# First q and k quarter in plain fp32, cross v weights in three fp32r parts, layer 1 residuals summed in PSUM, new engine orders

## The chip, the cores and the metric

The kernel runs on the 8 cores of one Trainium2 chip. A chip has two dies of four cores. Each core works alone on its own 128 tokens; no data passes between cores. The time is device microseconds of the slowest core, and the number compared is the median of several runs.

## What is computed

Two transformer layers, each of them self attention, cross attention to a context, and a feed-forward part, every one behind a layer norm and with a residual sum. The shapes are x (4, 256, 128) and context (4, 256, 96). Layer 0 has 16 heads of 64 and a gated feed-forward; layer 1 has 16 heads of 8, biases, and a plain one.

```python
h = _layernorm(x, ln1_g, ln1_b);  x = x + _attention(h, h, sa_wq, sa_wk, sa_wv, sa_wo, sa_bo)
h = _layernorm(x, ln2_g, ln2_b);  x = x + _attention(h, context, ca_wq, ca_wk, ca_wv, ca_wo, ca_bo)
h = _layernorm(x, ln3_g, ln3_b);  x = x + gated_gelu_ff(h)          # layer 0, 512 hidden
# layer 1: the same three steps with heads of 8, its biases, and gelu(h @ w1 + b1) @ w2 + b2
```

## The kernel before, in words

Each core holds one of the four sequences, its own 128 tokens first. Layer 0's self attention is computed for all 256 tokens (two tiles of 128), since layer 1 needs keys and values of all of them; layer 1's attention is computed for the core's own 128 tokens only.

Every engine walks a list of tasks that is written out by hand in `ORDER` (lines 65 to 101). A task is a kind, a unit and an index: `q01` is kind q, unit 0, index 1. Units 0 and 1 are the self attention of layer 0 for the two token tiles, 2 and 3 its cross attention, 4 and 5 self and cross attention of layer 1. The class `Counts` works out from the lists which semaphore value each wait needs and which of two PSUM banks (`side_bank`) a task takes; a task that takes a bank waits until its last user there is read out (`side`, `release_of`). Scores have three banks, transposed probabilities two, the product of probabilities and v one. Nothing is reordered at run time, so an early task whose input is late holds everything behind it on its engine.

The kinds that matter here:

- `warm`: a 128x128 product of ones that keeps TensorE (PE) busy; its result is never read (L532).
- `stat`, `z`, `ln`: layer norm. VectorE (DVE) takes statistics of the residual `X` (L883 to L887), GpSimd (POOL) takes the power -0.5 (L472), DVE normalises into `z` (L890), PE transposes (L538), DVE applies gain and bias (L896). For unit 0 it also makes a high and a low fp32r part (L901, L903).
- `wsplit0j`: quarter j of layer 0's q and k weights arrives in fp32; ScalarE (ACT) rounds it to a high part (L779), and DVE or POOL makes the low part (L872, L487).
- `q0j`, `k0j`: quarter j of q or k for all 256 tokens, each as two outputs of three fp32r products (high by high, high by low, low by high; L520 to L522). ACT copies the high part of the result (L787), DVE subtracts to get the low part (L909), and that frees the bank.
- `v1i`: cross attention's v. Index i is a token tile (i mod 2) and a half of the 1024 columns (i // 2). It is one fp32 product of 512 columns (L607), and ACT copies it out (L807). `v0i` is the same for self attention; its weights come by a DMA of 512 KB (L451).
- `SP`, `S`, `N`, `T`, `PV`, `o`: scores (L641, L654), their maximum and exponential (L925, L822), normalisation, transposition (L672), product with v (L700, L705), and output projection, whose four tasks sum in one PSUM bank (L725).
- `R`: in layer 1 the reciprocal of the row sums, spread and transposed to scale the output.
- `add`: DVE adds the sum of `o` to `X` (L964); POOL had added the bias row to `X` before (`x_bias`, L484).
- `scale`: DVE scales layer 1's q weights once (L979); `gate`, `up`, `down` are the feed-forward (L752, L764, L851, L986).

The split helper and the residual step before the change read:

```python
def split_product(o, w_h, w_l, a_h, a_l):
    mm(o, w_h, a_h, start=True, stop=False)
    mm(o, w_h, a_l, start=False, stop=False)
    return mm(o, w_l, a_h, start=False, stop=True)
...
tt_op(X[:, tt, :], side_bank[counts.bank["o", u, 0]][:, 0:D], X[:, tt, :], ALU.add).then_inc(x_ready, 1)
```

Of the kernel before, what the change touches and what calls it, by code (L numbers as in the profile page):

```python
# [70 lines left out]
        PV11 SP20 o10 T16 PV12 SP21 T17 q21 T20 o11 o12 T21 PV13 SP22 o13 T23 PV20 SP23 T22 ln11 v13 q30 T24 PV21 SP30 T25 o20  # L71
        T26 q31 SP31 PV22 T27 T30 o21 SP32 PV23 T31 T32 SP33 PV30 T33 o22 T34 o23 T35 PV31 T36 T37 PV32 o30 ln20 PV33 o31 o32
# [8 lines left out]
        S05 v03 T02 PV00 S06 T03 k10 T04 k11 S07 S10 PV01 k12 T05 T06 S11 PV02 S12 k13 T07 S13 PV03 T10 S14 T11 v10 S15 T12  # L81
        S16 T13 PV10 q20 S17 T14 v11 T15 PV11 S20 PV12 T16 S21 T17 S22 q21 T20 S23 PV13 T21 S24 S25 PV20 T23 T22 S26 q30 T24
        v13 S27 S30 T25 PV21 q31 S31 T26 S32 T27 PV22 S33 T30 S34 PV23 T31 S35 T32 S36 PV30 T33 S37 T34 T35 PV31 T37 T36 PV32
        PV33 gate00 gate01 k51 q41 q40 k40 k42 k43 k41 S40 S41 k50 S42 S43 T40 v41 S44 T41 v40 T42 R40 S45 S46 S47 R41 T46 R42
        T47 R43 v50 q50 q51 S50 S51 S52 T50 S53 S54 R50 S55 T53 S56 S57 R51 R52 T57 R53 up10 up11
    """,
    "dve": """
        stat01 stat00 z00 z01 ln00 ln01 wsplit00 wsplit01 k00 q00 q01 k01 S00 S01 N00 ctx10 S02 N01 q02 k02 wsplit10 S03 q03
        N02 S04 S05 k03 N03 N04 S06 S07 N05 N06 wsplit11 S10 k10 k11 N07 N10 S11 k12 S12 N11 N12 S13 k13 S14 N13 S15 add00
        stat10 S16 z10 N14 ln10 N15 S17 N16 q20 N17 S20 S21 N20 S22 S23 N21 N22 q21 N23 S24 add10 S25 stat11 N24 z11 S26 ln11  # L90
        S27 N25 q30 N26 S30 S31 N27 N30 S32 q31 S33 N31 N32 S34 S35 N33 N34 S36 scale11 N35 S37 N36 add20 N37 stat20 z20 ln20
        add30 stat21 z21 up00 scale10 ln21 down00 stat30 up01 z30 down01 stat31 ln30 z31 k51 ln31 q40 k40 k42 q41 S40 k43 S41
# [39 lines left out]
def signals_of(task):  # L132
# [133 lines left out]
def build(nc, x_in, ctx_in, wqk_sa, wq_ca, wk_ca, wv0_sa, wv0_ca, wo0, w1_0, w2_0,  # L266
# [791 lines left out]
```

## Time and profile before

| | us |
|---|---|
| median of 3 runs | 146.97 |
| lowest and highest of them | 146.81, 147.62 |
| the profiled execution, its own time | 147.38 |
| its span on the slowest core (core 0) | 145.4 |
| spans of all cores | 143.1 to 145.4 |
| busy on core 0: PE, ACT, DVE, POOL | 131.8, 104.6, 100.6, 17.5 |

The profiled execution's own time is 1.98 us more than the span of its slowest core, and 0.41 us above the median of the runs. A span runs from a core's first instruction to its last. Busy times count each instruction until its result is out; since instructions of an engine overlap, an engine that shows 100% busy isn't always at its peak rate. The spacing of the starts is the better measure of rate.

### The profile page before, as it was taken

To read this page: it belongs to the slowest core of one execution; us is meant where nothing else is said; L and a number is where in the kernel's file an instruction comes from. 1 tells how busy PE (TensorE), PEld (TensorE's weight loads), DVE (VectorE), ACT (ScalarE), POOL (GpSimd) and SP (SyncE) were. 2 spreads that over 40 slices of the span, in tenths; PEclk is the share of its full clock that TensorE was granted. 3 is DMA by queue.
4 is the path that set the end of the run, shared out by engine and by line. 5 is a ranking of instruction groups with operands and counts; after the bars stand their busy time and mean duration, and the time that the engine had idled before them with its cause. 6 is when DMAs were issued, how large, how long until landed. Compare 5 with 4: busy or idle time off the path is not lost.

```text
span 145.4 us, 3657 instructions; the slowest of 8 cores (143.1 to 145.4 us)
## 1 busy us (share of the span) xinstructions
PE 131.8 (91%) x1262; PEld 109.8 (75%) x1262; DVE 100.6 (69%) x287; ACT 104.6 (72%) x326; POOL 17.5 (12%) x38
## 2 busy tenths in 40 slices
PE   7899999999999999999999998977999956899773
PEld 7799477799978789878888888955787755766562
DVE  1455789899787968896899716777797443888420
ACT  3037789989978989787999864478899614798430
POOL 3403310000005000040000111210031020001110
PEclk9999999999999999999999999999999999999985
DMA  3799999960000000000000000000000000000000
GB/s 62 179 286 311 216 361 300 387 240 9 0 5 0 0 5 0 0 7 0 0 5 0 2 5 0 0 0 2 5 0 0 5 0 0 0 5 2 2 5 18
DMA packets 4018, 8.81 MB, mean 61 GB/s; under 512 B 832, under 2 KB 1568, under 8 KB 3872
## 3 DMA queue, kind: packets, MB, share of 16 engines
q1 hardware_dynamic: 3456, 7.82, 18.1%
q10 hardware_dynamic: 432, 0.36, 1.0%
q0 software_dynamic: 112, 0.39, 1.0%
q8 instruction: 11, 0.18, 0.5%
q14 instruction: 7, 0.06, 0.1%
HBM read 8.50 MB, written 0.07 MB: 59 GB/s over the span
## 4 chain that ended last, share of the span: by engine, by line
PE 68%; DMA 9%; issue 7%; ACT 5%; DVE 5%; SPq 2%; POOL 1%; ACTq 0%; DVEq 0%; POOLq 0%
PE bank L672 15%; PE bank L700 11%; PE bank L641 9%; DMA wv_sa_s<-in_wv_sa 9%; PE bank L725 6%; PE bank L607 4%; PE bank L764 3%; ACT probs L822 3%; PE bank L572 2%; PE bank L705 2%; PE bank L654 2%; PE bank L752 2%; PE bank L532 2%; PE bank L520 2%; PE bank L596 1%
## 5 line engine op out<-in xcount | busy, mean ns | idle before, releaser
L822 ACT ACTIVATE probs<-bank,neg_max 128x256 f32<-128x256 f32 x96 | 45.1, 497 | 5.0 <-DVE neg_max L925 5.0
L925 DVE TENSOR_REDUCE neg_max<-bank 128x2 f32<-128x512 f32 x48 | 31.9, 684 | 7.3 <-PE bank L654 3.6
L672 PE MATMUL bank<-ident,probs 128*128 128x128 f32 x192 | 27.8, 278 | 0.4 <-ACT probsT L834 0.3
L834 ACT ACTIVATE probsT<-bank 128x512 f32<-128x512 f32 x40 | 24.4, 619 | 2.2 <-PE bank L672 2.2
L672 PEld LDWEIGHTS bank<-ident,probs 128*128 128x128 f32 x192 | 21.2, 141 | 4.2 <-issue 3.3
L822 ACT ACTIVATION_READ_ACCUMULATOR probs<-bank,neg_max 128x1 f32 x96 | 22.0, 230 | 0.0
L933 DVE TENSOR_SCALAR probs<-probs,rd 128x256 f32<-128x256 f32 x64 | 19.9, 353 | 1.1
L532 PE MATMUL bank<-ones 128*128 128x128 f32 x114 | 16.9, 296 | 1.1 <-DVE ones L865 1.1
L700 PE MATMUL bank<-probsT,v 128*64 128x128 f32 x256 | 17.5, 279 | 0.0
L532 PEld LDWEIGHTS bank<-ones 128*128 128x128 f32 x114 | 15.3, 208 | 1.3 <-DVE ones L865 1.1
L700 PEld LDWEIGHTS bank<-probsT,v 128*64 128x64 f32 x256 | 13.7, 136 | 2.5 <-issue 1.7
L472 POOL TENSOR_TENSOR rstd<-ve,half_neg 128x1 f32<-128x1 f32 x10 | 5.6, 564 | 80.8 <-DVE ve L887 80.8
L725 PE MATMUL bank<-wo_s,o_un 128*128 128x128 f32 x80 | 12.3, 286 | 0.0
L725 PEld LDWEIGHTS bank<-wo_s,o_un 128*128 128x128 f32 x80 | 10.2, 191 | 1.9 <-issue 1.2
L641 PE MATMUL bank<-k_hi,q_hi 64*128 64x256 f32 x64 | 10.7, 329 | 0.2 <-issue 0.2
L641 PE MATMUL bank<-k_lo,q_hi 64*128 64x256 f32 x64 | 9.0, 278 | 0.0
L641 PEld LDWEIGHTS bank<-k_hi,q_hi 64*128 64x128 f32 x64 | 6.0, 184 | 3.9 <-issue 1.8
L641 PE MATMUL bank<-k_hi,q_lo 64*128 64x256 f32 x64 | 9.0, 276 | 0.0
L840 ACT ACTIVATE o_un<-bank 128x256 f32<-128x256 f32 x16 | 6.5, 407 | 2.4 <-PE bank L700 2.3
L929 DVE RECIPROCAL rd<-den 128x2 f32<-128x2 f32 x32 | 5.1, 160 | 3.6 <-ACT probs L822 3.4
L538 PE MATMUL bank<-ident,z 128*128 128x128 f32 x10 | 2.9, 295 | 4.6 <-DVE z L890 4.3
L909 DVE SCALAR_TENSOR_TENSOR q_lo<-bank,q_hi 128x512 fp32r<-128x512 f32 x8 | 5.5, 688 | 1.9 <-ACT q_hi L787 1.8
(105 smaller groups left out, 219.4 us busy)
## 6 DMA issues: line engine op xcount, KB each, us to landing
wo_s<-in_wo SPq DMA_DIRECT2D x1, 1024.0 KB, 17.2
probsT<-in_wqk_sa SPq DMA_DIRECT2D x3, 256.0 KB, 8.7
wv_sa_s<-in_wv_sa SPq DMA_DIRECT2D x1, 512.0 KB, 12.8
wq_ca_s<-in_wq_ca SPq DMA_DIRECT2D x1, 512.0 KB, 14.4
wo_s<-in_wo SPq DMA_DIRECT2D x1, 512.0 KB, 16.7
vcols<-in_vcols SPq DMA_DIRECT2D x1, 512.0 KB, 18.5
w_0s<-in_w SPq DMA_DIRECT2D x1, 512.0 KB, 18.0
wqk_sa_s<-in_wqk_sa SPq DMA_DIRECT2D x1, 512.0 KB, 17.2
```

What stands on the lines that cost most here:

```text
L472: nc.gpsimd.tensor_tensor(rstd[:, i:i + 1], ve[:, i:i + 1], half_neg[:, 0:1], ALU.pow).then_inc(rstd_ready, 1)
L532: mm(pv_bank[:, 3 * P:4 * P], ones[:, 0:P], ones[:, 0:P], start=True, stop=True)
L607: mm(b[:, :], a, wv0[u][:, half * 512:(half + 1) * 512], start=True, stop=True).then_inc(side_ready, 1)
L641: last = mm(banks_of[half][:, j * S:(j + 1) * S], q_part[cross][rs, t, ts], k_part[cross][rs, t, :], start=(n == 0), stop=(n == 2))
L672: last = nc.tensor.transpose(t_bank[g % 2][:, kb * 256 + j * P:kb * 256 + (j + 1) * P], probs[:, g % 4, j, kb * P:(kb + 1) * P], ident[:, :])
L700: last = mm(pv_bank[HD0 * par:HD0 * (par + 1), j * P:(j + 1) * P], V0[cross][:, kb, h * HD0:(h + 1) * HD0], probsT[:, (g + par) % 4, kb, j ...
L725: last = mm(b[:, 0:D], o_un[:, k, :], w[:, cross, k, :], start=(k == 0), stop=(i == 3 and k == ks[-1]))
L822: last = fn(probs[:, g % 4, j, :], score_bank[score_bank_of(g)][:, j * S:(j + 1) * S], ACT.Exp, bias=neg_max[:, g % 4, j:j + 1], accum_out ...
L834: fn(probsT[:, g % 4, :, :].rearrange("p a b -> p (a b)"), t_bank[g % 2][:, :], ACT.Copy).then_inc(t_copied_act, 1)
L840: fn(o_un[:, 2 * i:2 * i + 2, :].rearrange("p a b -> p (a b)"), pv_bank[:, 0:2 * P], ACT.Copy).then_inc(o_copied, 1)
L925: nc.vector.tensor_reduce(neg_max[:, g % 4, :], scores, AX.X, ALU.max, negate=True).then_inc(max_done, 1)
L933: last = nc.vector.tensor_scalar(probs[:, g % 4, j, :], probs[:, g % 4, j, :], rd[:, g % 4, j:j + 1], None, ALU.mult)
```

## The change

1. `wsplit00` is gone from ACT and DVE. `q00` and `k00` are two plain fp32 products each, taken from the weights as they land and from the unsplit `h32`.
2. `vsplit10` and `vsplit11` are new: ACT rounds a half of cross attention's v weights (96x512) to a high part, DVE makes the low part, both into the place that quarter 0's (unused) and quarter 1's split weights had. `v10`, `v11` and `v13` then are three fp32r products of 512 columns; `v12` stays one fp32 product.
3. In layer 1 the group of `o40` and of `o50` starts with a product of the identity by `X`, so that the bank holds the whole new residual. `stat40` and `stat50` read it from PSUM; `add40` and `add50` become copies from PSUM to `X`, listed behind `stat`; `z` waits for the copy.
4. The four orders are new. 14 of 57 `warm` tasks are gone from PE's.

No DMA is added, removed or moved.

```diff
     "pe": """
-        warm00 warm00 warm00 warm00 warm00 warm00 warm00 warm00 warm00 warm00 warm00 warm00 warm00 ln01 warm00 ln00 warm00
-        warm00 warm00 warm00 warm00 warm00 warm00 warm00 warm00 warm00 warm00 ctx10 warm00 k00 warm00 q00 warm00 warm00 warm00
-        warm00 warm00 q01 k01 SP00 v12 v00 v02 SP01 q02 k02 warm00 T00 T01 q03 v01 SP02 k03 v03 T02 PV00 SP03 T03 k10 k11 T04
-        SP10 PV01 T06 T05 k12 k13 SP11 PV02 T07 o00 o01 o02 T10 SP12 PV03 v10 o03 T12 T11 SP13 PV10 T13 ln10 v11 q20 T14 T15
...
-        o33 gate00 up00 ln21 warm00 warm00 warm00 warm00 down00 gate01 up01 down01 k51 ln30 q41 q40 ln31 k40 k42 k43 SP40 k41
-        warm00 warm00 k50 SP41 T40 T41 vbias00 SP42 v41 vbias01 T42 v40 R40 SP43 T43 PV40 R41 T44 T45 PV41 T46 R42 T47 PV42
-        o40 R43 PV43 o41 o42 o43 warm00 v50 ln40 warm00 warm00 warm00 q50 q51 SP50 warm00 warm00 warm00 warm00 warm00 warm00
-        SP51 warm00 warm00 warm00 T51 T50 SP52 R50 PV50 T52 T53 SP53 T54 R51 T55 R52 PV51 T56 T57 PV52 o50 R53 PV53 o51 o52
-        o53 warm00 warm00 warm00 ln50 warm00 warm00 up10 up11 down10
+        warm00 warm00 warm00 warm00 warm00 warm00 warm00 warm00 warm00 warm00 warm00 warm00 warm00 warm00 warm00 ln00 warm00
+        ln01 warm00 warm00 warm00 warm00 warm00 warm00 ctx10 q00 k00 warm00 v12 k01 q01 SP00 q02 warm00 warm00 warm00 v02 k02
+        SP01 v01 T00 q03 SP02 v00 k03 T01 v03 T02 SP03 PV00 T04 T03 k10 k11 SP10 PV01 T05 T06 o00 SP11 PV02 T07 o01 T10 SP12
+        PV03 T11 o02 o03 k12 T13 SP13 PV10 ln10 v10 T12 q20 q21 T14 T15 PV11 SP20 o10 T17 T16 PV12 SP21 PV13 k13 o11 o12 o13
+        T20 SP22 v11 T21 T22 v13 ln11 SP23 q30 q31 T24 T23 PV20 SP30 T25 o20 T26 PV21 SP31 PV22 T27 T30 o21 SP32 T31 T32 PV23
+        SP33 PV30 T33 o22 T34 o23 T35 PV31 T36 T37 PV32 o30 ln20 PV33 o31 o32 o33 gate00 up00 down00 ln21 gate01 up01 down01
+        k51 ln30 q40 warm00 q41 ln31 k40 k42 warm00 k50 SP40 k43 warm00 k41 T40 SP41 T41 vbias00 SP42 v41 v40 T42 T43 R40 PV40
+        SP43 R41 T44 vbias01 T45 PV41 T46 R42 T47 PV42 R43 o40 PV43 o41 o42 o43 warm00 warm00 ln40 warm00 warm00 warm00 q50
+        q51 SP50 v50 warm00 warm00 warm00 warm00 SP51 warm00 T50 T51 R50 SP52 PV50 T52 T53 R51 SP53 PV51 T54 T55 R52 o50 T56
+        T57 PV52 R53 PV53 o51 o52 o53 warm00 warm00 ln50 warm00 warm00 up10 up11 down10
     """,
     "act": """
-        wsplit00 ctx10 wsplit01 k00 q00 wsplit02 q01 k01 wsplit03 v12 S00 v00 v02 S01 q02 k02 S02 q03 T00 v01 S03 T01 k03 S04
...
-        PV33 gate00 gate01 k51 q41 q40 k40 k42 k43 k41 S40 S41 k50 S42 S43 T40 v41 S44 T41 v40 T42 R40 S45 S46 S47 R41 T46 R42
...
+        ctx10 q00 wsplit01 k00 wsplit02 v12 k01 q01 q02 wsplit03 S00 v02 k02 S01 S02 v01 q03 S03 T00 v00 k03 S04 T01 vsplit10
...
+        T36 PV32 PV33 gate00 gate01 k51 q40 q41 k40 k42 k50 k43 S40 S41 k41 T40 S42 S43 T41 v41 v40 S44 T42 R40 S45 S46 S47
...
     "dve": """
-        stat01 stat00 z00 z01 ln00 ln01 wsplit00 wsplit01 k00 q00 q01 k01 S00 S01 N00 ctx10 S02 N01 q02 k02 wsplit10 S03 q03
...
-        add30 stat21 z21 up00 scale10 ln21 down00 stat30 up01 z30 down01 stat31 ln30 z31 k51 ln31 q40 k40 k42 q41 S40 k43 S41
...
+        stat01 stat00 z01 z00 ln00 ln01 q00 wsplit01 k00 k01 S00 q01 q02 S01 ctx10 N00 S02 k02 N01 S03 q03 S04 N02 S05 k03 N03
+        N04 S06 wsplit10 S07 N05 wsplit11 N06 S10 k10 S11 N07 N10 S12 vsplit10 S13 N11 N12 k11 S14 N13 S15 scale10 add00
...
+        z20 ln20 scale11 add30 stat21 up00 z21 ln21 down00 stat30 up01 z30 down01 stat31 ln30 z31 k51 ln31 q40 k40 k42 S40 k50
...
     """,
...
+WHOLE_V = (("v", 1, 2),)
+V_HOME = {(1, 0): 0, (1, 1): 1}
...
+        def v_parts(u, half):
+
+            return [w[0:(P, DC)[u], V_HOME[u, half], :, :].rearrange("p a b -> p (a b)") for w in (wqk_hi, wqk_lo)]
...
+                            if u == 0 and whole(i):
+
+                                last = mm(b[:, j * S:(j + 1) * S], wqk_f[:, i, which, j * P:(j + 1) * P], h32[:, :], start=True, stop=True)
+                                continue
...
+                        if in_parts(task):
+
+                            pe.wait_ge(v_lo_ready, nth(v_lo_ready, "vsplit", u, half))
...
+                            last = split_product(b[:, :], (h_hi, c_hi)[u][:, ts], (h_lo, c_lo)[u][:, ts],
+                                                 *v_parts(u, half))
...
+                        if layer == 1 and i == 0:
+
+                            pe.wait_ge(x_bias, nth(x_bias, "z", 3 + cross, 0))
+                            mm(b[:, 0:D], ident[:, :], X[:, 0, :], start=True, stop=False)
...
+                        for which in "qk":
+
+                            act.wait_ge(side_ready, nth(side_ready, which, 0, V_HOME[u, i]))
+                        fn(v_parts(u, i)[0], wv0[u][:, i * 512:(i + 1) * 512], ACT.Copy).then_inc(v_hi_ready, 1)
...
+                        tokens = X[:, i, :]
+                        if u >= 4:
+                            tokens = side_bank[counts.bank["o", u, 0]][:, 0:D]
+                        nc.vector.bn_stats(stats[:, i, :], tokens).then_inc(stats_done, 1)
...
+                            nc.vector.tensor_copy(X[:, tt, :], total).then_inc(x_ready, 1)
```

## Rows read from the trace of the kernel before

**Rows 1.** The cores: span and mean granted clock of two of the eight.

```profile
core 0: 145.4 us, clock 0.983
core 6: 145.2 us, clock 0.988
```

**Rows 2.** Core 0, the chain that ended last: start us, us, what.

```profile
4.03 12.75 DMA wv_sa_s<-in_wv_sa
16.93 1.95 PE bank L607 x4
...
20.33 0.12 PE bank L520
...
21.40 0.22 PE bank L532 x2
...
23.21 0.86 PE bank L607 x2
...
87.78 0.30 DVE x_res L964
```

**Rows 3.** Core 0, stretches: length, busy of PE PEld DVE ACT POOL, granted clock.

```profile
17.00:87.00 70.00, 69.84 (x723) 58.19 (x724) 56.34 (x162) 61.36 (x197) 5.05 (x10) 1.00 0.22 73
25.00:35.00 10.00, 10.00 (x102) 8.53 (x103) 9.18 (x26) 9.54 (x34) 0.00 (x0) 1.00 0.67 248
104.00:114.00 10.00, 9.54 (x99) 7.57 (x98) 7.91 (x19) 9.82 (x40) 1.69 (x5) 1.00 0.00 0
```

**Rows 4.** Core 0, timeline of ACT, DVE and PE, 8 to 15 us.

```profile
8.47 0.63 ACT L779 ACTIVATE wqk_sa_hi<-probsT 128x512 fp32r<-128x512 f32 x1 [5.06 <-DMA probsT<-in_wqk_sa]
...
10.99 0.63 ACT L779 ACTIVATE wqk_sa_hi<-probsT 128x512 fp32r<-128x512 f32 x1 [0.79 <-DMA probsT<-in_wqk_sa]
...
11.54 0.58 ACT L787 ACTIVATE k_hi<-bank 128x512 fp32r<-128x512 f32 x1
...
12.27 0.68 DVE L909 SCALAR_TENSOR_TENSOR k_lo<-bank,k_hi 128x512 fp32r<-128x512 f32 x1
...
13.01 0.19 PEld L520 LDWEIGHTS bank<-h_hi,wqk_sa_hi 128*128 128x128 f32 x1 [0.27 <-DVE k_lo L909]
...
14.62 0.38 PE L641 MATMUL bank<-k_hi,q_hi 64*128 64x256 f32 x2
```

**Rows 5.** Core 0, the chain from 94 us on, columns as in group 2.

```profile
94.01 1.18 PE bank L764 x8
...
136.56 0.30 DVE x_res L964
136.88 0.30 DVE stats L883
...
137.66 0.56 POOL rstd L472
...
140.99 2.09 PE bank L764 x8
```

**Rows 6.** Core 0, groups by line: busy, mean ns of one, idle before.

```profile
L890 DVE TENSOR_SCALAR z<-x_res,mv,rstd 128x128 f32<-128x128 f32 x10 | 3.4, 345 | 4.0 <-POOL rstd L472 3.9
L896 DVE TENSOR_SCALAR h<-bank,cols 128x128 f32<-128x128 f32 x7 | 2.8, 407 | 1.8 <-PE bank L538 1.7
```

**Rows 7.** Core 0, timeline of DVE, PE and ACT, 89 to 104 us.

```profile
89.73 1.12 DVE L986 SCALAR_TENSOR_TENSOR hidden<-bank,cols,gate 128x128 f32<-128x128 f32 x4
...
91.95 1.95 PE L752 MATMUL bank<-h_ff,w_0s 128*128 128x128 f32 x16
...
102.58 0.81 ACT L801 ACTIVATE qk_lows<-bank,cols 128x128 fp32r<-128x128 f32 x2 [0.54 <-PE bank L596]
103.28 0.47 ACT L822 ACTIVATE probs<-bank,neg_max 128x256 f32<-128x256 f32 x1
```

**Rows 8.** Core 2, then core 4: the stretch 118 to 122 us, columns as in group 3.

```profile
118.00:122.00 4.00, 3.41 (x15) 3.15 (x15) 0.82 (x4) 1.08 (x3) 0.46 (x1) 0.57 0.00 0
118.00:122.00 4.00, 2.03 (x15) 1.86 (x16) 1.37 (x4) 1.51 (x4) 0.62 (x2) 1.00 0.00 0
```

More of the change, by code:

```diff
@@ L85 @@
-        T47 R43 v50 q50 q51 S50 S51 S52 T50 S53 S54 R50 S55 T53 S56 S57 R51 R52 T57 R53 up10 up11
+        ctx10 q00 wsplit01 k00 wsplit02 v12 k01 q01 q02 wsplit03 S00 v02 k02 S01 S02 v01 q03 S03 T00 v00 k03 S04 T01 vsplit10
+        T02 S05 v03 S06 PV00 k10 T03 T04 S07 S10 T05 PV01 k11 T06 S11 S12 T07 PV02 T10 S13 PV03 T11 S14 k12 S15 vsplit11 T13
+        v10 T12 S16 q20 PV10 S17 T15 PV11 T14 q21 S20 T17 T16 PV12 S21 S22 PV13 k13 T20 S23 v11 S24 v13 T21 T22 S25 q30 S26
+        q31 T23 T24 PV20 S27 S30 T25 PV21 T26 S31 S32 T27 T30 PV22 S33 S34 T31 PV23 S35 T32 S36 T33 PV30 S37 T34 T35 PV31 T37
@@ new lines @@
+        ln11 S25 N24 S26 N25 q30 S27 N26 q31 S30 N27 S31 N30 S32 N31 S33 N32 S34 N33 S35 N34 S36 S37 N35 N36 add20 N37 stat20
+        z20 ln20 scale11 add30 stat21 up00 z21 ln21 down00 stat30 up01 z30 down01 stat31 ln30 z31 k51 ln31 q40 k40 k42 S40 k50
+        S41 q41 k43 S42 S43 k41 vbias00 R40 S44 R41 S45 T43 S46 S47 R42 PV40 T44 vbias01 T45 R43 PV41 PV42 PV43 stat40 add40
+        z40 ln40 q50 S50 q51 S51 S52 R50 S53 T51 S54 R51 S55 PV50 T52 S56 S57 R52 T54 T55 PV51 T56 R53 PV52 PV53 stat50 add50
@@ L96 @@
+        z50 ln50 down10
     """,
     "pool": """
-        stat00 stat01 wsplit02 wsplit03 z00 stat10 vclear10 z01 stat11 z11 z10 stat20 z20 stat21 stat30 z21 stat31 z30 z31 R40
-        R41 R42 R43 stat40 z40 R50 R51 R52 R53 stat50 z50
+        stat01 stat00 wsplit02 z00 wsplit03 vclear10 stat10 z10 z01 stat11 z11 stat20 z20 stat21 z21 stat30 stat31 R40 z30 R41
+        R42 R43 z31 stat40 z40 R50 R51 R52 R53 stat50 z50
     """,
@@ L114, in in_order, with whole, in_parts @@
     return f"{kind}{u}{i}" in PLACES[engine]
+def whole(j):
+    return not in_order("act", "wsplit", 0, j)
+def in_parts(task):
+    return in_order("act", "vsplit", task[1], task[2] // 2) and task not in WHOLE_V
 def splitter(j):
@@ L550, in _ @@
                         if u == 0:
-                            pe.wait_ge(w_lo_ready(i), nth(w_lo_ready(i), "wsplit", 0, i))
-                            for tt in range(TT):
-                                pe.wait_ge(h_lo_ready, nth(h_lo_ready, "ln", 0, tt))
+                            if whole(i):
+                                pe.wait_ge(wqk_loaded[i], 16)
+                                for tt in range(TT):
+                                    pe.wait_ge(h32_ready, nth(h32_ready, "ln", 0, tt))
+                            else:
+                                pe.wait_ge(w_lo_ready(i), nth(w_lo_ready(i), "wsplit", 0, i))
+                                for tt in range(TT):
+                                    pe.wait_ge(h_lo_ready, nth(h_lo_ready, "ln", 0, tt))
                         else:
@@ L827, in _ @@
                         if g < 4:
-                            act.wait_ge(w_lo_ready(g), nth(w_lo_ready(g), "wsplit", 0, g))
+                            if whole(g):
+                                for which in "qk":
+                                    act.wait_ge(side_ready, nth(side_ready, which, 0, g))
+                            else:
+                                act.wait_ge(w_lo_ready(g), nth(w_lo_ready(g), "wsplit", 0, g))
                         else:
@@ L937, in _ @@
                         if g < 4:
-                            dve.wait_ge(w_lo_ready(g), nth(w_lo_ready(g), "wsplit", 0, g))
+                            if whole(g):
+                                for which in "qk":
+                                    dve.wait_ge(side_ready, nth(side_ready, which, 0, g))
+                            else:
+                                dve.wait_ge(w_lo_ready(g), nth(w_lo_ready(g), "wsplit", 0, g))
                         else:
@@ L963, in _ @@
                         dve.wait_ge(o_part, nth(o_part, "o", u, 3))
-                        tt_op(X[:, tt, :], side_bank[counts.bank["o", u, 0]][:, 0:D], X[:, tt, :], ALU.add).then_inc(x_ready, 1)
+                        total = side_bank[counts.bank["o", u, 0]][:, 0:D]
+                        if layer == 0:
+                            tt_op(X[:, tt, :], total, X[:, tt, :], ALU.add).then_inc(x_ready, 1)
+                        else:
+                            nc.vector.tensor_copy(X[:, tt, :], total).then_inc(x_ready, 1)
                     elif kind == "down":
```

42 lines of the change are left out of this document (26 added, 16 removed).

## The prediction

> **What bounds the kernel now.** I read the list of cores first, then the chain of waits of the slowest core, then its busy time by stretch. Core 0 sets the time and core 6 is 0.2 us behind, so a saving must reach both [rows 1]. On core 0 the chain waits until 16.93 us for the v weights of self attention, and from there to the residual sum at 87.78 it is PE work almost without a gap; PE is busy 69.84 of the 70 us from 17 to 87 [rows 2, 3]. So layer 0's attention costs what PE has left to do after 16.93. ACT and DVE are close behind it: 9.54 and 9.18 of 10 us from 25 to 35 [rows 3]. Behind 88 us the bound changes hands: PE, DVE, POOL and ACT work in turn, and from 104 to 114 ACT is busy 9.82 of 10 [rows 3]. At the end a DVE and POOL chain runs alone [rows 5].
>
> **The start.** Quarter 0's weights have landed when ACT begins to split them, at 8.47 [rows 4]. After the change q00 begins then. One fp32 product of 512 columns takes 0.86 on PE [rows 2], two of 256 the same, so q00 and k00 are done by about 10.3 with ACT and DVE spared the split (0.63 and about 0.68, the durations of rows 4). But little of it reaches the scores. The next task, k01, needs the bank that k00's low part frees; ACT does k00's high part behind `wsplit01`, which waits for its DMA until 10.99 [rows 4]. So the high part stays at 11.54, the low part at 12.27, PE's next quarter at 13.01 and SP00 at 14.62 [rows 4]: no gain there. On cores where PE's queue of `warm` tasks and not the DMA sets the start, the new position of `wsplit01`, behind q00's high part, costs some 0.3.
>
> The gain is in what PE does in the holes. v12 moves ahead of SP00 into time that `warm` had. q02 moves ahead of the wait for the v weights: six fp32r passes of 256 columns at 0.12 [rows 2], 0.70 in all. v02, now the first to use the landed weights, also needs a bank that q01's low part frees at about 16.95; against 16.93 that is nothing. POOL's `wsplit03` now stands behind `z00`, which waits for a DMA; I walked it to 20.1, ahead of q03's other inputs.
>
> **Layer 0's PE work behind 16.93.** Less by q02, 0.70, and by one `warm` between k02 and T00, 0.22 [rows 2]. v10, v11 and v13 change from one fp32 product, 0.86, to three fp32r passes of 512 columns. No row shows such a pass; twice the 256-column pass of 0.12 is 0.23, so 0.70 a task, 0.16 saved each, 0.48 in all (bounds: 0, if a wide pass costs more than it should, and 0.66 at half of 0.43 a pass). Fp32 shows as two passes of 0.43 here. The Trainium skill (FP8 and Floating Point Precision, TensorE Precision Notes) says that true fp32 is four passes through the array; three of four would save 0.21 a task and put the sum 0.16 lower, while no run here shows a 512-column fp32r pass.
>
> Sum: 1.40 less work. Against it one stall: q03's bank waits for k02's low part, which DVE reaches behind S01, N00 and S02; walking the rows' durations gives some 0.3 idle on PE. Taken: **-1.05** on core 0, bounds -1.4 and +0.7. The upper bound is the cost of the new splits put on the path whole: twice an ACT copy of 0.63 and a DVE subtraction of 0.68 [rows 4] are 2.6 if nothing covers them, of which the 1.4 saved and some half us of ACT slack are taken off. I cost the splits at nothing, because PE is what ends last there; the cover is thinnest between 25 and 35, where ACT has 0.46 left. ACT comes into that stage ahead, since it has done q02 by 17 us. `scale10`, moved by some 50 us, lies in DVE's slack.
>
> **Feed-forward.** On DVE, z21 now stands behind up00 (1.12 [rows 7]), so ln21 is later, but PE does down00 meanwhile, four `warm` tasks are gone, and `scale10` no longer holds up ln21. up00 from about 89.5, z21 0.345, transposition 0.3 and ln21 0.407 [rows 6] bring PE's next gate to 91.95, where it is now [rows 7]. Taken: 0, bounds -0.3 and +0.4.
>
> **Residual in PSUM.** Twice in layer 1 the chain goes add, statistics, POOL; the add takes 136.56 to 136.88 [rows 5]. It leaves the chain: the copy that replaces it comes behind the statistics, under POOL's 0.56 [rows 5], and z finds it done. If that cover were gone, the copy would cost its 0.30 again. That is -0.32 twice. Statistics from PSUM aren't in the trace. The bounds are 0 and what a read from PSUM adds in the nearest pair, 0.407 for h against 0.345 for z [rows 6]: 0.06 each. I take 0.06, since the two are alike but for the source. PE's identity product is 0.22 (two passes as in `warm` [rows 2]) ahead of o40 and o50, where PE waits for DVE's scaled outputs anyway; its wait for the bias row is long met. Taken: **-0.52**, bounds -0.64 and 0.
>
> **Layer 1's new orders.** k50 goes ahead of SP40 and ACT does k41 behind S41. Today S40's exponentials start at 103.28, right behind the two pieces of k41 [rows 7], but k50's pieces, which come instead, last as long. ACT then runs without a gap, and what it has to do is the same but for the order. Taken: 0, bounds -0.65 (ACT's gaps before 103 close) and +0.5 (SP53 comes behind R51 and DVE does R50 ahead of S53).
>
> **Sum.** -1.05 - 0.52 = -1.57 on the profiled execution, 147.38 to 145.81. That execution is 0.41 above the median of the runs, so the median goes from 146.97 to **145.4**. I expect core 6 to gain as much, since the same PE work and the same adds go there.
>
> **Rivals.** A measurement of this kernel can tell about 0.5%, 0.73 us, from no change: faster is below 146.24, slower above 147.70.
>
> 1. *The gain in layer 0 is eaten.* ACT and DVE, with 9.54 and 9.18 of 10 us taken [rows 3] and the splits added, become the bound between 17 and 45, and PE waits for copies of transposed probabilities. Only the residual's 0.52 is left: 146.45. For it: the thin cover. Against it: the whole addition is 1.3 on ACT and PE's demand comes down by half as much as it gains.
> 2. *The orders of layer 1 pay too.* The bounds of -0.65 there and -0.3 in the feed-forward come in: 144.5. For it: ACT's gaps before 103. Against it: from 104 on it is full [rows 3].
> 3. *The clock falls at the start, and it gets slower.* Fourteen `warm` tasks go, seven of them ahead of T00. By my walk PE is idle from 11.9 to 13.0 and does 2.8 us of work between 8.5 and 13 (q00, k00 and v12 at 0.86, one filler at 0.22). Idling has a price in this trace: between 118 and 122 core 4, with 2.03 of 4 us busy, keeps 1.00, but core 2 shows 0.57 [rows 8], and the eight passes of the last product take 2.09 at the 1.2 GHz level against 1.18 at 2.4 [rows 5]. If the grant falls before 13 us, q01, k01, SP00 and q02, 3.0 us of passes, take 3.0 more on the path: 148.4. It decides from 2.3 us of passes at the low level on the slowest core (1.57 and 0.73). Against it: the stretch is busier than core 4's, which held. The Trainium skill (TensorE: Matmul & The Clock Gate, What's actually happening) calls the throttled state the default, which activity releases. By that rule taking fillers out is the risk of this change; the rows say that it strikes some cores and not others.
>
> **How the numbers follow.** Forecast 0.56 (its own range 144.9 to 146.0), rival 1 0.22, rival 2 0.12, rival 3 0.10. Faster: the forecast and rival 2, 0.68, and 0.04 of rival 1 for cores on which part of the gain stays: 0.72. Slower: rival 3, and nothing of the others reaches 147.70: 0.10. The same: 0.18. The range takes in rival 2 and rival 1 with half us above it, and leaves out rival 3 and a tenth more: 144.3 to 147.0.
>
> **What would show it.** Right: SP00 near 14.6 on a core whose second quarter lands near 11, PE busy almost without a gap from 17 on, v10's three passes near 0.23 apart, layer 0's last sum about 1.05 earlier than 87.78, and statistics that start when o53 ends, near 0.35 long. Wrong: idle time of PE between 20 and 45 released by ACT or DVE (rival 1), a granted clock below 1.00 between 9 and 17 (rival 3), POOL waiting for the copy, or a feed-forward longer than now.

## The result, and the profile after

The changed kernel takes **145.60 us** (median of 22 runs, 144.96 to 147.09) against 146.95 (median of 22 runs of the kernel before on the same chip). The ratio is 0.9919, 95% interval 0.9896 to 0.9943: faster by 0.8%. (The ratio, and every count and median below, leaves out the few runs that were slow as a whole.) The forecast was 145.4. The time is as forecast, but it isn't made up as forecast, and most of this section and the next is about that.

The list of cores of the changed kernel, one profiled execution of 145.87 us:

```profile
core 0: 142.9 us, clock 1.000
core 1: 143.3 us, clock 1.000
core 2: 142.3 us, clock 0.999
core 3: 144.0 us, clock 1.000
core 4: 142.9 us, clock 1.000
core 5: 143.0 us, clock 0.998
core 6: 143.5 us, clock 1.000
core 7: 143.7 us, clock 1.000
```

Against [rows 1] look at the right-hand column first. The other six cores of the kernel before:

```profile
core 1: 144.1 us, clock 0.988
core 2: 144.5 us, clock 0.988
core 3: 144.7 us, clock 0.988
core 4: 144.0 us, clock 1.000
core 5: 144.8 us, clock 0.982
core 7: 143.1 us, clock 1.000
```

Six of its eight cores had a mean granted clock of 0.982 to 0.988; in the changed kernel none is below 0.998. The slowest core is another one, too: core 0 has become one of the quickest, core 3 sets the time.

Core 3 of the changed kernel by stretches (columns as in [rows 3]):

```profile
17.00:87.00 70.00, 69.76 (x731) 59.21 (x730) 59.86 (x168) 63.08 (x199) 6.08 (x10) 1.00 0.22 72
25.00:35.00 10.00, 10.00 (x104) 8.57 (x103) 9.76 (x26) 9.79 (x32) 0.95 (x1) 1.00 0.66 251
104.00:114.00 10.00, 9.39 (x103) 7.71 (x106) 8.09 (x22) 9.58 (x39) 1.90 (x6) 1.00 0.01 2
```

PE is still busy practically all the way through layer 0. ACT and DVE, at 9.79 and 9.76 of 10 us, carry the new splits without making PE wait: from the first product with self attention's v weights to the last sum of layer 0, PE waits 0.1 us or more in one place only, at 21 to 22 us on three cores of eight (below), ahead of the splits. Rival 1 isn't there.

PE's timeline on core 3: the start of layer 0, and v10 in three parts between 45 and 46 us.

```profile
17.03 0.83 PE L551 MATMUL bank<-ones 128*128 128x128 f32 x6
17.70 1.10 PE L645 MATMUL bank<-wv_sa_s,h 128*128 128x512 f32 x2
...
22.21 0.38 PE L539 MATMUL bank<-h_hi,wqk_sa_hi 128*128 128x256 f32 x1 [0.24 <-DVE k_lo L973]
...
45.28 0.48 PE L539 MATMUL bank<-wqk_sa_hi,c_hi 96*128 96x512 f32 x1
45.60 0.39 PE L540 MATMUL bank<-wqk_sa_lo,c_hi 96*128 96x512 f32 x1
45.83 0.39 PE L541 MATMUL bank<-wqk_sa_hi,c_lo 96*128 96x512 f32 x1
```

v10's second and third part start 0.23 apart, the pass length that the prediction had estimated; from the first to the second it is 0.32 (a row's own duration is longer, since matmuls overlap; starts are what counts). The line at 22.21 is the stall that it had walked out: q03 waits 0.24 us for k02's low part (0.47 and 0.54 on cores 5 and 6, nothing on the other five). The line at 17.70 it did not foresee: v02, the first product with the v weights of self attention, begins there, and ahead of it stand three `warm` products and not a wait for a DMA.

For the stages behind layer 0 take a core whose clock did not fall in either kernel, core 4. VectorE's timeline, the kernel before and then the changed one: layer 0's last addition, the first step behind each attention of layer 1, the final addition.

```profile
87.19 0.29 DVE L964 TENSOR_TENSOR x_res<-bank,x_res 128x128 f32<-128x128 f32 x1 [2.22 <-PE bank L725]
...
116.50 0.29 DVE L964 TENSOR_TENSOR x_res<-bank,x_res 128x128 f32<-128x128 f32 x1 [0.65 <-PE bank L725]
116.83 0.29 DVE L883 BATCH_NORM_STATS2 stats<-x_res 128x6 f32<-128x128 f32 x1
...
136.33 0.29 DVE L883 BATCH_NORM_STATS2 stats<-x_res 128x6 f32<-128x128 f32 x1
...
141.70 0.29 DVE L968 TENSOR_TENSOR x_res<-bank,x_res 128x128 f32<-128x128 f32 x1 [2.77 <-PE bank L764]
```

```profile
86.17 0.29 DVE L1034 TENSOR_TENSOR x_res<-bank,x_res 128x128 f32<-128x128 f32 x1 [1.80 <-PE bank L768]
...
115.76 0.30 DVE L945 BATCH_NORM_STATS2 stats<-bank 128x6 f32<-128x128 f32 x1 [0.58 <-PE bank L768]
116.39 0.29 DVE L1036 COPY x_res<-bank 128x128 f32<-128x128 f32 x1
...
135.26 0.30 DVE L945 BATCH_NORM_STATS2 stats<-bank 128x6 f32<-128x128 f32 x1 [0.58 <-PE bank L768]
...
140.64 0.29 DVE L1040 TENSOR_TENSOR x_res<-bank,x_res 128x128 f32<-128x128 f32 x1 [2.77 <-PE bank L807]
```

The addition ahead of the statistics is gone, and the copy that replaces it stands behind them, as designed. Yet from layer 0's last addition to the final one it is 54.51 before and 54.47 after. The 0.64 us of two additions were to be saved here; nothing came of them.

So three questions: where did the residual's gain go, what did layer 0 give, and what is the rest, since 0.04 and a layer 0 that ended 0.6 earlier (average over the cores of the two profiled executions, 87.03 to 86.47) are not 1.35?

### The profile page after: what moved, and what is told of

Same layout as the page of the kernel before. It is cut to its first block, busy times and chain, and to the rows that moved or that the text cites. A ratio compares the mean times of both kernels' runs of the same rounds, so it can differ in the third digit from the quotient of the medians.

```text
span 144.0 us, 3611 instructions; the slowest of 8 cores (142.3 to 144.0 us)
## 1 busy us (share of the span) xinstructions
PE 129.3 (90%) x1237; PEld 108.2 (75%) x1237; DVE 102.0 (71%) x288; ACT 104.9 (73%) x327; POOL 17.6 (12%) x38
## 4 chain that ended last, share of the span: by engine, by line
PE 62%; ACT 9%; issue 9%; DVE 8%; DMA 7%; POOL 2%; SPq 1%; ACTq 0%; DVEq 0%; POOLq 0%
PE bank L711 12%; PE bank L739 11%; PE bank L680 9%; DMA probsT<-in_wqk_sa 7%; PE bank L768 6%; ACT probs L871 4%; PE bank L600 3%; PE bank L539 3%; PE bank L795 2%; PE bank L807 2%; PE bank L624 2%; PE bank L541 2%; PE bank L540 2%; PE bank L693 2%; DVE neg_max L989 2%
## 5 line engine op out<-in xcount | busy, mean ns | idle before, releaser
L989 DVE TENSOR_REDUCE neg_max<-bank 128x2 f32<-128x512 f32 x48 | 32.5, 684 | 6.1 <-PE bank L693 3.8
L711 PE MATMUL bank<-ident,probs 128*128 128x128 f32 x192 | 27.3, 277 | 0.1
L887 ACT ACTIVATE probsT<-bank 128x512 f32<-128x512 f32 x40 | 23.7, 615 | 3.3 <-PE bank L711 3.2
L997 DVE TENSOR_SCALAR probs<-probs,rd 128x256 f32<-128x256 f32 x64 | 20.6, 365 | 1.1
L871 ACT ACTIVATION_READ_ACCUMULATOR probs<-bank,neg_max 128x1 f32 x96 | 21.4, 223 | 0.0
L551 PE MATMUL bank<-ones 128*128 128x128 f32 x86 | 14.4, 316 | 1.1 <-DVE ones L918 1.1
L551 PEld LDWEIGHTS bank<-ones 128*128 128x128 f32 x86 | 13.0, 228 | 1.3 <-DVE ones L918 1.1
L850 ACT ACTIVATE o_un<-bank,cols 128x128 fp32r<-128x128 f32 x8 | 3.0, 456 | 5.5 <-PE bank L624 5.5
L973 DVE SCALAR_TENSOR_TENSOR k_lo<-bank,k_hi 128x512 fp32r<-128x512 f32 x8 | 5.5, 687 | 1.8 <-ACT k_hi L836 1.7
```

Of the source, the lines that this page charges most:

```text
L551: mm(pv_bank[:, 3 * P:4 * P], ones[:, 0:P], ones[:, 0:P], start=True, stop=True)
L711: last = nc.tensor.transpose(t_bank[g % 2][:, kb * 256 + j * P:kb * 256 + (j + 1) * P], probs[:, g % 4, j, kb * P:(kb + 1) * P], ident[:, :])
L871: last = fn(probs[:, g % 4, j, :], score_bank[score_bank_of(g)][:, j * S:(j + 1) * S], ACT.Exp, bias=neg_max[:, g % 4, j:j + 1], accum_out ...
L887: fn(probsT[:, g % 4, :, :].rearrange("p a b -> p (a b)"), t_bank[g % 2][:, :], ACT.Copy).then_inc(t_copied_act, 1)
L973: nc.vector.scalar_tensor_tensor(part_of(task, 1), b[:, :].rearrange("p (a c) -> p a c", a=len_of(task)), SCALE0 if kind == "q" else 1.0, ...
L989: nc.vector.tensor_reduce(neg_max[:, g % 4, :], scores, AX.X, ALU.max, negate=True).then_inc(max_done, 1)
```

## The experiments

All kernels are built from the changed kernel's code (e5 from the kernel before), mostly by exchanging parts of the four order lists, so that each step can be had alone. "Full clock" is a core with a mean granted clock of 0.996 or more, "fallen" one below 0.992. The stage columns are read as above, from VectorE's timeline of cores at full clock: layer 0 from its first product with `wv_sa` to its last addition (mean over the cores), "tail" from there to the final addition (good to about 0.02). Within the tail, "self attention" is the time from the last addition of the feed-forward block to the statistics behind o43. The last column is the device time less the slowest core's span.

| kernel | layer 0 | tail | span at full clock, mean | cores fallen | slowest span, median | outside |
|---|---|---|---|---|---|---|
| before | 70.91 | 54.50 | 143.77 | 321 of 680 | 145.10 | 1.92 |
| changed | 69.45 | 54.45 | 142.88 | 6 of 176 | 143.65 | 1.92 |
| e1_residual_only | 70.93 | 54.25 | 143.66 | 6 of 64 | 144.70 | 1.97 |
| e2_old_l1_orders | 69.41 | 54.35 | 142.76 | 6 of 72 | 143.90 | 2.62 |
| e3_old_l0_orders | 70.92 | 54.88 | 144.18 | 0 of 80 | 144.75 | 2.61 |
| e4_v_whole | 70.03 | 54.42 | 143.31 | 5 of 80 | 144.10 | 1.94 |
| e5_before_fillers | 70.92 | 54.50 | 143.76 | 12 of 80 | 144.35 | 1.91 |
| e6_no_identity | 70.92 | 53.84 | 143.15 | 15 of 80 | 143.90 | 2.48 |
| e7_early_first_v | 70.02 | 54.45 | 142.87 | 3 of 24 | 143.20 | 1.96 |
| e8_first_quarter_split | 69.28 | 54.41 | 143.43 | 2 of 56 | 144.40 | 1.91 |
| e9_o50_early | 69.43 | 54.33 | 142.82 | 0 of 48 | 143.50 | 1.92 |
| e10_o50_early_fillers | 69.43 | 54.35 | 142.71 | 0 of 48 | 143.50 | 2.69 |
| e11_old_self_attention | 69.79 | 54.25 | 142.68 | 8 of 80 | 143.70 | 2.83 |
| e12_fillers_in_self_attention | 69.45 | 54.21 | 142.61 | 2 of 88 | 143.60 | 2.68 |

The last column is a warning. For six kernels it is 2.5 to 2.8 instead of 1.9, and no engine shows anything in that time. What sets it stays open (it doesn't go with the number of instructions: e5 has 3707 and 1.91, e2 3646 and 2.62). The medians of those six carry some 0.7 us that no stage of the profile shows, so I compare spans and stages below, and medians only among kernels with 1.9.

### Where the residual's gain went

**e1**, the residual alone:

```diff
 # all four order lists as in the kernel before, except, on VectorE, in both units of layer 1:
-  add40 stat40 z40        add50 stat50 z50
+  stat40 add40 z40        stat50 add50 z50
```

> The orders of the kernel before on all engines, nothing whole and no v in parts; only the layer 1 residual goes through PSUM (statistics ahead of the copy in both units). From layer 0's last addition to the final addition, on a core whose clock does not fall, the kernel before takes 54.50 us and the changed one 54.45. Theory A (the residual saves one 0.32 us addition per unit and the new layer 1 orders gave both back): 53.85 here, median 146.3 us. Rival B (the statistics are no earlier in the end, because the copy or the identity product delays what follows): 54.4 to 54.5, median 146.9. If clock drops are a matter of chance between runs and not of the change, as many cores below 0.99 as in the kernel before (six of eight in its profiled execution).

Measured: tail 54.25, 146.6 us median (ratio 0.9969, 0.9926 to 1.0012). Less than half of theory A's 0.64 arrived, and rival B isn't right either. So a part, 0.25, is gained, 0.2 is lost again to the changed kernel's orders (54.25 to 54.45), and some 0.4 is missing in e1 itself. (e2, below, has the same lists for layer 1 and 54.35; against it the gain is 0.15 and the loss 0.1. Most of the loss is in self attention, 22.08 against 21.95 in both.)

**e6**, the same without the identity product, so that the residual is missing from the sum:

```diff
-  mm(b[:, 0:D], ident[:, :], X[:, 0, :], start=True, stop=False)
-  last = mm(b[:, 0:D], o_un[:, k, :], w[:, cross, k, :], start=(layer == 0 and k == 0), stop=(i == 3 and k == ks[-1]))
+  last = mm(b[:, 0:D], o_un[:, k, :], w[:, cross, k, :], start=(k == 0), stop=(i == 3 and k == ks[-1]))
```

> The kernel of e1_residual_only without the two products of the identity by X, so it leaves the layer 1 attention residual out of the sum; the statistics are still taken from PSUM ahead of the copy. e1 took 54.25 us from layer 0's last addition to the final one, the kernel before 54.50, and the addition that went was worth 0.64. Theory (the identity products stand on TensorE's path and cost the missing 0.39, 0.16 in self attention and 0.25 in cross attention): 53.85. Rival (they are covered by waits for VectorE's outputs, as the prediction had it, and something else is later): 54.2.

Measured: tail 53.84. The two kernels on core 4, VectorE (e1, then e6):

```profile
86.80 0.29 DVE L1037 TENSOR_TENSOR x_res<-bank,x_res 128x128 f32<-128x128 f32 x1 [2.21 <-PE bank L771]
...
116.25 0.30 DVE L948 BATCH_NORM_STATS2 stats<-bank 128x6 f32<-128x128 f32 x1 [0.58 <-PE bank L771]
...
135.68 0.30 DVE L948 BATCH_NORM_STATS2 stats<-bank 128x6 f32<-128x128 f32 x1 [0.58 <-PE bank L771]
```

```profile
87.35 0.29 DVE L1036 TENSOR_TENSOR x_res<-bank,x_res 128x128 f32<-128x128 f32 x1 [2.22 <-PE bank L770]
...
116.60 0.30 DVE L947 BATCH_NORM_STATS2 stats<-bank 128x6 f32<-128x128 f32 x1 [0.58 <-PE bank L770]
...
135.82 0.30 DVE L947 BATCH_NORM_STATS2 stats<-bank 128x6 f32<-128x128 f32 x1 [0.58 <-PE bank L770]
```

From the addition to the first statistics 29.45 with the identity product and 29.25 without, from there to the second 19.43 and 19.22: 0.2 for each product, 0.41 in all. 54.50 less 53.84 is 0.66, the two additions' 0.64. That settles it: the statistics from PSUM do what they should, and PE pays 0.2 a time for adding X, on the path.

**e9**, an attempt to hide one of them. In cross attention of the changed kernel PE does R52 (130.67), the identity product (130.90), T56 and T57 (131.42) and PV52, and then waits 0.37 us for the `rd_wide` of R53 (core 4, PE):

```profile
130.67 0.30 PE L752 MATMUL bank<-ident,rd_wide 128*128 128x128 f32 x1
130.90 0.46 PE L765 MATMUL bank<-x_res,ident 128*128 128x128 f32 x2
...
131.42 1.04 PE L711 MATMUL bank<-ident,probs 128*128 128x128 f32 x8
...
133.41 0.30 PE L752 MATMUL bank<-ident,rd_wide 128*128 128x128 f32 x1 [0.37 <-POOL rd_wide L523]
```

That wait doesn't cover the identity product, though it stands behind it: on VectorE the reciprocal of R53 is listed behind the copy of T56, and PE does T56 behind the identity product. The edit brings the product ahead of R52:

```diff
-  T54 T55 R52 o50 T56 T57
+  T54 T55 o50 R52 T56 T57
```

> The changed kernel with one swap in TensorE's order: o50, which holds the identity product of cross attention, stands ahead of R52 instead of behind it. In the changed kernel TensorE is idle there for 0.38 us (133.03 to 133.41 on core 4), waiting for GpSimd's rd_wide. Theory (the identity product costs its 0.2 only because it stands behind that wait, in work that TensorE can't catch up): from the statistics of self attention to those of cross attention 19.1 to 19.3 where the changed kernel takes 19.49; median 145.3 to 145.4. Rival (the last steps are held by the chain of the reciprocals and not by TensorE's work): 19.45 or more, median 145.6.

Measured: statistics to statistics 19.36 against 19.49, tail 54.33, 145.46 us median (ratio 0.9891, 0.9851 to 0.9932). The gain is 0.13, between the two theories: 0.21 of the wait for R53 stays and a new one of 0.14 follows. The time doesn't tell it apart from the changed kernel; only the stage shows it.

### What layer 0 gave

**e4**, v whole again:

```diff
-  vsplit10 vsplit11          (ScalarE and VectorE)
```

> The changed kernel with no v product in parts: v10, v11 and v13 are again one plain fp32 product each, and ScalarE and VectorE lose their two splits. Theory (TensorE is the bound through layer 0, ScalarE and VectorE have cover for the splits): each of the three tasks 0.86 us where the three parts take 0.69, so layer 0 takes 69.53 + 0.5 = 70.0 us from the first v task to its last addition, median 146.1. Rival (the splits cost ScalarE and VectorE as much as TensorE saves): 69.5 or less, median 145.6 or less.

Measured: layer 0 70.03 against 69.45, 146.04 us median. Of these 0.58 us, 0.13 is the stall ahead of q03, which came on six cores here and on three of the changed kernel (0.29 and 0.16 on average over eight). On cores without it layer 0 takes 69.71 and 69.74 here and 69.27 to 69.35 in the changed kernel. So the three tasks in parts are worth 0.44, 0.15 each; 0.16 was estimated. The rule cited in the prediction (the Trainium skill, FP8 and Floating Point Precision, TensorE Precision Notes) gave 0.21; this run bears out the rows' 0.16 and not that.

**e7**, the fillers ahead of v02:

```diff
 # TensorE
-  SP00 q02 warm00 warm00 warm00 v02
+  SP00 q02 v02
 # VectorE
-  k01 S00 q01
+  k01 q01 S00
```

> The changed kernel without the three filler products ahead of v02, and with VectorE doing q01's low part ahead of the maxima S00. In the changed kernel v02 starts at 16.26 to 17.70 us (mean 17.0), right behind the fillers, at about the time that q01's low part frees its bank, while the v weights have landed by 15.4 to 17.1. Theory D (the new start is a chain of TensorE, ScalarE and VectorE and no longer the landing): v02 starts 0.5 to 0.7 earlier on most cores, layer 0's last addition 0.4 to 0.7 earlier, median 145.0. Rival (the landing of the v weights, or S00's later maxima, holds it): within 0.1 of the changed kernel, 145.6.

Measured: v02 starts at 16.14 (median of the cores) against 16.95, but layer 0 takes 70.02, and the spans at full clock are equal, 142.87 and 142.88. (The median of its three runs is 145.17 us, ratio 0.9896, 0.9792 to 1.0000: too few to say more.) Core 4 shows why (PE):

```profile
15.98 1.02 PE L647 MATMUL bank<-wv_sa_s,h 128*128 128x512 f32 x2
17.55 0.39 PE L541 MATMUL bank<-h_hi,wqk_sa_hi 128*128 128x256 f32 x1 [0.55 <-DVE q_lo L975]
```

v02 comes earlier, and k02 then waits 0.55 for the bank that q02's low part frees. Theory D's first half holds (the start is a chain of banks, no longer a landing); the gain doesn't.

**e8**, quarter 0 split:

```diff
+  wsplit00          (first on ScalarE; ahead of q00 on VectorE)
```

> The changed kernel with quarter 0 split again: ScalarE makes its high part first, VectorE its low part ahead of q00's, and q00 and k00 are three fp32r passes each. Theory (plain fp32 lets q00 begin a copy and a subtraction earlier, and what follows to v02 is one chain behind q00): SP00 and v02 0.4 to 1.2 later than in the changed kernel (v02 at a mean of 17.5 to 18.2), and layer 0's last addition as much later, median 146.0 to 146.7. Rival (quarter 1's landing and the banks set k01 in any case, as the prediction had it): v02 within 0.2 of 17.0, median 145.6.

Not settled. In the profiled execution v02 starts at 17.2 (mean over the cores) against 17.0, as the rival says; and layer 0's last addition comes at 86.50 against 86.47, since no core has the stall ahead of q03 here. But over 7 runs the spans at full clock are 143.43 against 142.88. So plain fp32 in the first quarter is worth between nothing and 0.55, and no row of one execution shows the larger figure.

**e3**, layer 0 as before with the new orders behind it:

```diff
 # up to the feed-forward block: the order lists of the kernel before; then those of the changed kernel,
 # with scale10 on VectorE behind up00, where the kernel before has it
```

> The reverse: the orders of the kernel before up to the feed-forward block (first quarter split, every v whole), the changed kernel's orders from there on. Layer 0 must end where it did before (70.85 us from the start of the first v task to the last addition, that addition at a median over the cores of 87.0). From there to the end 54.45 on a core without a drop. If half of the measured 1.35 us came from layer 0: median about 146.95 - 0.05 = 146.9 where drops stay as common as before. If the vanished drops belong to the layer 1 orders: few cores below 0.99 and a median of 146.2 or less. If they belong to the start and layer 0: drops as before.

Measured: layer 0 70.92, tail 54.88, not 54.45. The 0.4 is in the feed-forward block (7.92 from layer 0's last addition to the last one of the block; 7.51 in both the kernel before and the changed one): `scale10` stands between up00 and z21, 0.42 and 0.17, and z21 is on the path in the new order. So moving `scale10` is a needed part of the new order. And no core of 80 fell.

### What the clock gave

Over 85 runs, 321 of 680 cores of the kernel before had fallen, and every single run had at least one. A fallen core's span is 144.76 on average, one at full clock 143.77. In the changed kernel it is 6 of 176. In the profiled execution of the kernel before, two of the six falls begin in self attention (101.1 us on core 1, 101.7 on core 6), one behind ln40 (118.4, core 2) and three behind ln50 (139.3 to 140.5, cores 0, 3 and 5).

**e5**, the kernel before with fillers and nothing else:

```diff
-  warm00 v50 ln40                  o53 warm00 warm00 warm00 ln50
+  warm00 v50 (5 x warm00) ln40     o53 (8 x warm00) ln50
```

> The kernel before with five more filler products ahead of ln40 and five ahead of ln50, in the 1.62 us in which TensorE waits for z there; nothing else. Theory C (the clock of the kernel before falls because TensorE sits idle in these two places, and the residual through PSUM took part of that idle time away, 1.62 to 1.24 us): the share of cores whose mean clock is below 0.992 falls from 118 of 248 to 15% or less, the clean cores' span stays at 143.8, and the median falls to about 146.0 with no work removed. Rival (the drops belong to other places, or the fillers delay the transposition): 40% or more, median 146.9 or more.

Measured: fallen 12 of 80, spans at full clock 143.76 (143.77 before), median 146.29 us (ratio 0.9966, 0.9937 to 0.9996). PE's idle time ahead of the two transpositions is 0.5 instead of 1.62 on core 4. Ten products that compute nothing take time off: 0.64 us between the medians, with an interval of 0.06 to 0.9. Theory C holds; its share of fallen cores, 15%, is just met. The Trainium skill (TensorE: Matmul & The Clock Gate, A second HAM failure mode: psum-queue depth-cycling) describes a kernel whose clock goes up and down because of short idle times between groups of products; this run agrees as far as idle times of 1.6 us go, but here a core falls once in a profiled execution, if it falls at all.

**e2** and **e11** carry the old orders of self attention, e11 with nine of e5's ten fillers:

```diff
 # e2: after o33, all of the kernel before's orders, statistics first
 # e11: those for feed-forward and self attention; then the changed kernel's, o50 ahead of R52, fillers as in e5
```

> The changed kernel up to the feed-forward block, and from there the orders of the kernel before on all four engines, with the residual through PSUM. Theory A: from layer 0's last addition to the end 53.85 us where the changed kernel takes 54.45, and a median 0.6 us under the changed kernel's 145.6, so 145.0. Rival B: 54.4 and 145.6. A rival of the clock (the new layer 1 orders are what keeps the clock from falling, worth 0.7 to 1.0 us on the cores where it fell before): the drops at the last product come back and the median is 145.6 to 146.0 although the stage is 53.85 on cores without a drop.

> As e10_o50_early_fillers, but feed-forward and layer 1 self attention in the orders of the kernel before (as in e2_old_l1_orders), cross attention as in e10. Theory: self attention 21.95 (as in e1 and e2) against 22.08, so clean cores 0.1 shorter; the clock falls on 5 to 12% of the cores in self attention (as in e1, e2 and e6, where one or two cores show 22.4 to 22.7 there), so that the median is no better than e10's. Rival (fillers ahead of ln40 and ln50 are enough): no more drops than in e10 and a median 0.1 lower.

Measured: e2's tail is 54.35, so theory A's 53.85 falls with e1's; cores fell on 6 of 72. e11: 8 of 80, as its theory had it, and its profile says where. Core 1, then core 0, which kept its clock (columns as in [rows 3]):

```profile
94.00:98.00 4.00, 2.84 (x19) 2.33 (x20) 2.85 (x9) 3.47 (x9) 0.21 (x1) 1.00 0.01 2
98.00:100.00 2.00, 1.80 (x14) 1.50 (x14) 1.87 (x6) 0.83 (x3) 0.00 (x0) 0.89 0.00 0
100.00:106.00 6.00, 6.00 (x26) 4.95 (x25) 3.57 (x9) 5.51 (x21) 0.00 (x0) 0.50 0.01 3
...
100.00:106.00 6.00, 5.41 (x41) 4.21 (x39) 4.88 (x14) 5.46 (x21) 0.29 (x1) 1.00 0.01 3
```

Behind PE's waits at the head of self attention (0.62 and 0.72 us) core 1 is granted half the clock (1.2 GHz) for over six microseconds; it has 26 matmul records in the last stretch where core 0 has 41, and its self attention takes 24.14 instead of 21.95. The place is the same wherever the old orders of self attention stand behind the residual in PSUM: all seven falls in the profiled executions of e1, e2, e6 and e11 begin at 99 to 104 us.

**e12**, the fillers moved to that place:

```diff
-  ln30 q41 q40 ln31 k40 k42 k43
+  ln30 warm00 warm00 q41 q40 ln31 k40 k42 warm00 warm00 warm00 k43
 # and none of the nine ahead of ln40 and ln50
```

> As e11_old_self_attention, with the fillers moved: none of the ten ahead of ln40 and ln50, instead two behind ln30 (where TensorE is idle for 0.62 us) and three ahead of k43 (0.72 us). On the cores of e11 where the clock fell, it fell at 98 to 106 us, behind these two waits. Theory C (idle time of TensorE just ahead of a stretch is what lets the clock fall there): in self attention the drops go, 10 of 96 cores to 2 of 100 or fewer over all; self attention 21.95 on every core, the rest as in e9 (19.36), clean cores' span about 142.7. Rival (the old order is worse for another reason than idle time): 8% of the cores or more still below 0.992, self attention 22.4 or more on some of them.

Measured: fallen 2 of 88, self attention 21.95 on every core. The same stretches on core 1:

```profile
94.00:98.00 4.00, 3.43 (x24) 2.76 (x22) 2.87 (x10) 3.21 (x9) 0.55 (x1) 1.00 0.00 0
98.00:100.00 2.00, 1.95 (x14) 1.64 (x14) 1.61 (x6) 1.48 (x4) 0.00 (x0) 1.00 0.01 4
100.00:106.00 6.00, 5.21 (x37) 4.09 (x37) 5.18 (x14) 5.35 (x19) 0.00 (x0) 1.00 0.01 3
```

Core 0 did fall in this execution, but at 121 us, in cross attention, ahead of which e11's fillers had been taken out. Theory C holds here as well, as to the place; 8 of 80 against 2 of 88 is too few cores to put a figure on it. e12 has the shortest span at full clock of all, 142.61, but its median is 146.2 us, since 2.68 lie outside the span.

**e10** added e5's ten fillers to e9.

> As e9_o50_early, with five more filler products ahead of ln40 and five ahead of ln50 (TensorE is idle there for 1.45 us each). Theory C: the few clock drops that are left (6 of 176 cores in the runs of the changed kernel) go, to 1 of 100 or fewer, stages as in e9, median 0 to 0.3 below e9's. Rival: the fillers hold up the transposition and both stages are longer, or drops stay at 3% or more because they come from other places.

It tells nothing on the clock: no core of 48 fell in either. The stages are the same, so the fillers cost nothing there, and the median is 146.25 us because of the time outside.

## Why the prediction was right in the time and wrong in the parts

| step | predicted | measured | from |
|---|---|---|---|
| start of the first v product | 0 | +0.53 | 16.20 to 16.73, mean over the cores of five and six executions (their own means: 16.00 to 16.41, 16.11 to 17.22) |
| layer 0 behind it | -1.05 | -1.43 | 70.92 to 69.49, the same executions |
| feed-forward | 0 | 0.00 | 7.51 in both |
| residual in PSUM | -0.52 | -0.25 | e1 (-0.15 by e2) |
| layer 1's orders | 0 | +0.20 | changed kernel against e1 (+0.10 against e2) |
| the clock | not in the sum | about -0.5 | slowest spans -1.45, spans at full clock -0.89 |

(The executions are those of before, e1, e3, e5 and e6 for the old layer 0, and of the changed kernel, e2 and e9 to e12 for the new.) The parts without the clock come to -0.95, which is what the spans at full clock show, -0.89; the clock makes it -1.35 in the median.

**Layer 0.** The PE work came down by more than the 1.40 counted: on cores without the q03 stall, which came on some only, by 1.64 (70.92 to 69.28). The v tasks in parts gave what was estimated (e4). 0.15 of the rest is a gap of PE ahead of a score product near 66 us, which every core of the kernel before has and none of the changed one; the other 0.1 was not looked for. The splits cost nothing, as taken. The step that failed is "v02 also needs a bank that q01's low part frees at about 16.95; against 16.93 that is nothing". It is nothing on core 0, where v02 did start at 16.91 and layer 0 ended 1.58 earlier (87.78 to 86.20). But the other cores had begun their first v product between 15.31 and 16.67 in the kernel before, and all of them now wait for the same chain of banks: v02 starts 0.08 to 0.10 us behind the end of q01's low part on all eight cores (core 3, VectorE, against PE's 17.70):

```profile
16.93 0.68 DVE L973 SCALAR_TENSOR_TENSOR q_lo<-bank,q_hi 128x512 fp32r<-128x512 f32 x1
```

(PE's three fillers end there too; e7, which takes them out, does q01's low part earlier as well, so it doesn't tell the two apart.) The gain was read from the one core that ended last, and another core took its place.

**The residual.** The step that failed is "PE's identity product ... ahead of o40 and o50, where PE waits for DVE's scaled outputs anyway". 0.22 was the right price and 0.41 for both was paid in full (e6). In self attention PE doesn't wait at all from the identity product to the end of o43 (changed kernel, core 4, from 113.64 us on), and the wait in cross attention hangs on PE's own work behind the product (e9). The read of statistics from PSUM, taken at 0.06, costs 0.01: 0.30 against 0.29. The copy is covered by POOL, as predicted.

**The orders of layer 1** cost 0.1 to 0.2, inside the bounds given, and rival 2 (that they pay) is out. What they do pay is not in the stage at all: with them, 16 of 464 cores fell (6 of 176 in the changed kernel, none of 80 in e3, 5 of 80 in e4, 3 of 24 in e7, 2 of 56 in e8, none of 48 in e9); with the old ones and the statistics from PSUM, 27 of 216 (6 of 64 in e1, 6 of 72 in e2, 15 of 80 in e6).

**The clock.** Rival 3 asked whether taking fillers out lets the clock fall at the start; in the changed kernel's profiled execution it is 1.00 on every core from 9 to 45 us. The risk is real all the same. In that of e7, whose PE list is the same up to there, core 0 waits 0.83 and 0.70 us between 12 and 14.5 us and then falls:

```profile
15.00:18.00 3.00, 3.00 (x20) 2.55 (x19) 1.89 (x3) 0.60 (x1) 0.49 (x2) 0.50 1.06 257
```

That core's span is 145.2 us, the others' 142.5 to 144.0. But the prediction had the price of a fall in its own rows, 2.09 against 1.18 [rows 5], and clocks of 0.983 and 0.988 on the two slowest cores [rows 1], and took them as given. It asked only what the change might make worse. With 321 of 680 cores fallen, the slowest of the eight was a fallen one in 77 of 85 runs (2 of 22 in the changed kernel), so whatever shortens PE's idle times ahead of ln40, ln50 or in self attention's first products was worth half a microsecond. The residual does that by itself: 1.62 us of idle time ahead of ln50 become 1.23 in e1. Why 1.45 us in the changed kernel are as harmless as they are, I can't say from these runs.

The forecast came out right by luck, because two misses cancelled: 0.6 us too much from the parts, 0.5 left out of the clock.

## What to carry to other kernels

The time is the slowest core's, so walk a change through all cores' start times and ask which one is slowest afterwards; a gain on a wait that only the slowest core has ends at the next core. When the list of cores shows clocks below 1.00 in some of them, look for the idle stretches of PE ahead of the fall and price them in the forecast too; a filler put there cost the stage nothing here and by the medians was worth more than what the residual's edit saved. And work moved from an idle-looking VectorE to TensorE is free only if TensorE has an idle time later on the same path, not merely a wait nearby: a wait covers nothing if what it waits for hangs on TensorE's own work behind the addition.

## What was not expected of the hardware

Fillers alone made the kernel before 0.64 us faster by the medians (e5, interval 0.06 to 0.9), about half of the whole change. A fall of the clock is worth 1.0 us of span on a core (144.76 against 143.77), in one execution 2.2 in self attention (24.14 against 21.95, e11). The statistics took 0.30 us from PSUM and 0.29 from SBUF. And the time outside the slowest core's span is 1.9 us in eight kernels and 2.5 to 2.8 in six others that differ from them in the order of their instructions or in a few matmuls; its cause is open.
